# Attention with projection units between its matmuls: fourteen smaller units per chunk for seven, a division in turned blocks, and a first load in three parts

## The chip, the cores and the metric

The kernel runs on one core of a Trainium2 chip. The metric is the time of one execution in device microseconds (us); the median of three runs is taken. The engines are named as in the profile: PE is TensorE (PEld its weight loads), DVE VectorE, ACT ScalarE, POOL GpSimd, and SP the engine that issues all transfers here.

## What is computed

A transformer layer on x of 4 batches, 2048 tokens and 256 features, in float32: a layer norm, causal attention of 16 heads of 16 features with rotary position angles, then a second layer norm and a mixture of 8 experts of which each token takes 2.

```python
x = x + attention(layernorm(x), Wq, Wk, Wv, Wo, bo)
x = x + experts(layernorm(x), w1, b1, w2, b2, centroids, w_route)

def attention(x):                       # b=4, n=2048, 16 heads of 16
    q, k, v = x @ Wq.T, x @ Wk.T, x @ Wv.T          # split by head
    q, k = rope(q), rope(k)                         # t * cos + rot(t) * sin
    scores = einsum(q, k) / 16 + causal_mask
    return (softmax(scores) @ v) @ Wo.T + bo
```

The change lies in the attention, up to the stores of its output. Wo and the experts come after it and stay as they are.

## The kernel before

**Projection.** The 8192 tokens are 16 chunks of 512. For a chunk, x is normalised (`xn`), turned on PE (`xnT`), multiplied by the weights in three products each (a high and a low part of either side), and q and k are rotated: DVE multiplies by cosines and sines (`cosed`, `sined`), POOL or DVE adds, and the result is split in two parts. q and k parts go to `parts_dram`, v to `v_dram`, all by SP. The first five chunks (`AHEAD`) are projected before the attention, at one go; buffers alternate, so chunk 4 writes the buffers of chunk 2, and ACT's high part of chunk 4 waits till chunk 2's parts are stored (`q_high`).

**Attention.** A group is one batch and four heads; there are 16. A step is one chunk of queries (c) against one block of 128 keys (kb). It has two score tiles (two heads each, 128 keys x 2 x 512 queries at most), for each of which PE does two matmuls (L654) and ACT one exponential (L785); then PE does the four heads' outputs, eight matmuls (L674), into one of two accumulator banks. On the diagonal a tile is 512, 384, 256 or 128 queries wide and POOL masks it (L849). Score tiles go through a ring of three slots of two PSUM banks each. The order of the 640 steps is written by `step_order`: 40 a group, 24 full ones and 16 diagonal ones, the two kinds alternating where they can, and a group's last diagonal mixed with the next group's first steps. In PE's program step n stands as: second score tile of step n + 1, outputs of step n - 1, first score tile of step n + 2.

**Units.** The other eleven chunks are projected inside the attention, one a group in groups 0 to 10. The work of a chunk is cut into units which stand between the steps at fixed places (`UNIT_AT`: 4, 11, 13, 21, 23, 25, 32 of 40; place 4 is step 0 in the first group). A unit takes a slot of the ring like a score tile: `TURN` is eight transposes (L688), `Q_EVEN` to `K_ODD` six matmuls of 512 columns each (L590), `V_EARLY` and `V_LATE` twelve of 256 (L598). DVE reads the slot (L986 and L988 for the turn, L1003 and L1004 for q and k, L996 for v), and the slot is used again three entries of the ring later. A unit stood after the step's second group of score matmuls, so between the two score tiles of one step.

**End of a chunk of queries.** DVE copies the accumulator out (`o_copied`, L1012, which frees the bank), copies the sums beside the outputs (L1015), takes 128x512 reciprocals (L1017) and multiplies (L1021); SP stores the result. The accumulator has 32 rows a head: 16 outputs, and 16 copies of the sum.

**Start.** SP's program is in order: the first group's heads are loaded in two halves of 1024 tokens, the first after chunk 2's stores are issued, the second once chunk 3 is stored, with the x of chunk 5 issued behind it. PE's first unit, the turn of chunk 5, stands at step 0.

Of the kernel before, what the change touches and what calls it, by code (L numbers as in the profile page):

```python
# [14 lines left out]
P = 128  # L15
# [135 lines left out]
def qk_loads(heads, parts_dram, b, g, t=slice(0, N)):  # L151
    for to, picked, q in ((heads.q, QPART, 0), (heads.k, KPART, 1)):
        for side in range(SIDES):
            for r, part in enumerate(picked):
                row = side * ROWS + r * HD
                by_head = parts_dram[part, q, bass.ds(b, 1)].rearrange("o (d g j s) t -> s d (o g) j t", g=NG, j=PAIRS, s=SIDES)
                yield (to[row:row + HD, :, t].bitcast(F32),
                       by_head[side, :, bass.ds(g, 1), :, t].rearrange("d o j t -> d (o j) t"))


def load_heads(sp, heads, parts_dram, v_dram, b, g, loaded, blocks=slice(0, NKB)):
    for to, source in qk_loads(heads, parts_dram, b, g, slice(blocks.start * P, blocks.stop * P)):
# [87 lines left out]
def step_order():  # L250


    order, ending = [], []
# [5 lines left out]
    for g in range(GROUPS):  # L259
        full = [[(g, c, kb) for kb in range(c * TT)] for c in range(NC)]  # L260
        diagonal = [[(g, c, c * TT + t) for t in range(TT)] for c in range(NC)]
        if ending:
            alternate(ending, full[1])
        else:
            order.extend(full[1])
# [3 lines left out]
        alternate(diagonal[0], full[3][TT:])  # L269
        order.extend(full[3][2 * TT:])  # L270
# [5 lines left out]
TURN, Q_EVEN, Q_ODD, K_EVEN, K_ODD, V_EARLY, V_LATE = range(7)  # L276
UNIT_AT = {4: TURN, 11: Q_EVEN, 13: Q_ODD, 21: K_EVEN, 23: K_ODD, 25: V_EARLY, 32: V_LATE}
UNITS = len(UNIT_AT)
LATER = NCH - AHEAD

# [6 lines left out]
def ring_order(steps):  # L287
# [13 lines left out]
def attend(nc, ctx, kept, area, x, wqkv, cos, sin, head_mask, tri, ident_sb, bank, bounded, parts_dram, v_dram, att_dram,  # L301
# [9 lines left out]
    sums = area("b_sums", [P, CH])  # L311
# [91 lines left out]
    first_loaded = sem("b_first_loaded")  # L403
    scores_summed = sem("b_scores_summed")
# [56 lines left out]
    with nc.Block() as block:  # L461
        @block.sync
        def _(sp):
# [72 lines left out]
            for n in range(len(steps)):  # L536
# [18 lines left out]
                if at == 20 and g < LATER:  # L555
# [4 lines left out]
                if at == 34 and g < LATER:  # L560
                    sp.wait_ge(unit_read, g * UNITS + V_LATE + 1)
# [15 lines left out]
        def _(pe):  # L577
# [64 lines left out]
            def scores(m):  # L642

                g, c, kb = steps[m // 2]
                if m % 2 == 0 and first_of[g, c] == m // 2:
                    if g == 0 and c < 2:
                        pe.wait_ge(first_loaded, 16 * LOADS)
                    else:
                        pe.wait_ge(qkv_loaded[g % 2], 16 * LOADS * (g // 2 + 1))
# [29 lines left out]
            def unit(i, kind):  # L679

                j = i * UNITS + kind
                to = unit_slot(j)
                slot_free(ring_at[False, j])
                if kind == TURN:
                    pe.wait_ge(f_xn_ready, i + 1)
                    for k in range(KD):
                        for t in range(TT):
                            mm = pe.transpose(to[:, k, t * P:(t + 1) * P], xn[0][:, t, k * P:(k + 1) * P], ident_sb[:])  # L688
# [1043 lines left out]
```

## Time and profile before

| what | us |
|---|---|
| median of 3 runs | 1813.82 (1810.17 to 1814.42) |
| the profiled execution | 1811.88, of which span 1809.8 |
| PE, ACT, DVE, POOL busy | 1674.3, 1347.3, 973.2, 828.7 |
| projection of five chunks, till PE's first scores | 0 to 91 |
| from there to the first outputs | 91 to 123 |
| the rest of the first group | 123 to 190 |
| ten groups with units | 190 to 960 |
| five groups without, and the last chunk | 960 to 1290 |
| Wo and experts | 1304 to 1810 |

The busy time of PE is that of matmuls whose ends are modelled, so a PE that only just keeps pace with another engine looks busy too. How far apart two of its instructions start tells more, and the rows below give starts. The profiled execution and the median differ by 2 us.

### The profile page before, as it was taken

The numbers are of one execution on the slowest core, as the hardware profiler recorded it, in microseconds if no ns is written. First come the engines' busy times: TensorE is split into PE (matmuls) and PEld (weight loads), VectorE is DVE, ScalarE is ACT, GpSimd is POOL, SyncE is SP. The second block draws the span as 40 slices with busy tenths as digits, with TensorE's granted clock in tenths as the row PEclk, the third lists the DMA queues.
The fourth block names the chain that finished last, engine by engine and source line by source line (L and its number), as shares of the span: only waits on it lengthen the run. The fifth ranks groups of instructions, "written<-read, shape, count | busy, mean of one in ns | idle before, by whom it ended". The sixth has DMA issues, their size and how long they took to land. (4 is left out here: it accounts for less than half of the span.)

```text
span 1809.8 us, 32626 instructions
## 1 busy us (share of the span) xinstructions
PE 1674.3 (93%) x11815; PEld 879.9 (49%) x11815; DVE 973.2 (54%) x1825; ACT 1347.3 (74%) x1725; POOL 828.7 (46%) x835
## 2 busy tenths in 40 slices
PE   5649999999999999999999999999569999999998
PEld 4514333333333333333343333333258888888887
DVE  6714543444444454544533344333358887878787
ACT  3437888878888888888889999999555656555553
POOL 2604544444544444544444344333345555555552
PEclk9869999999999999999999999999889999999999
DMA  4895456373654727566274665160111212121201
GB/s 148 239 227 103 101 131 95 109 124 86 128 97 128 123 71 133 94 142 96 80 126 92 129 103 70 42 103 7 60 45 36 70 35 70 35 70 35 70 12 36
DMA packets 106674, 167.23 MB, mean 92 GB/s; under 512 B 11148, under 2 KB 72756, under 8 KB 98612
## 3 DMA queue, kind: packets, MB, share of 16 engines
q1 hardware_dynamic: 106548, 165.57, 42.3%
q8 instruction: 77, 1.26, 0.3%
q14 instruction: 49, 0.40, 0.1%
HBM read 98.41 MB, written 67.11 MB: 91 GB/s over the span
## 5 line engine op out<-in xcount | busy, mean ns | idle before, releaser
L785 ACT ACTIVATE b_probs<-bank 128x1024 f32<-128x1024 f32 (+3 forms) x1280 | 1034.9, 963 | 159.6 <-PE bank L654 157.8
L849 POOL TENSOR_TENSOR b_probs<-b_probs,b_tri 128x256 f32<-128x256 f32 x512 | 372.2, 740 | 607.5 <-ACT b_probs L785 607.4
L674 PE MATMUL bank<-b_probs,b_v 128*32 128x512 f32 (+3 forms) x5120 | 606.1, 546 | 3.4 <-POOL b_probs L849 3.4
L654 PE MATMUL bank<-b_q,b_k 48*128 48x512 f32 (+3 forms) x2560 | 515.3, 448 | 37.3 <-DVE a_xnT L988 13.2
L654 PEld LDWEIGHTS bank<-b_q,b_k 48*128 48x128 f32 x2560 | 229.5, 185 | 591.9 <-ACT b_probs L785 450.9
L1514 POOL TENSOR_TENSOR c_hid<-c_hid 128x512 fp32r<-128x512 f32 x128 | 165.2, 1292 | 195.5 <-ACT c_hid L1461 195.4
L1656 DVE SCALAR_TENSOR_TENSOR c_acc<-bank,c_gates,c_acc 128x256 f32<-128x256 f32 x448 | 191.5, 472 | 67.7 <-PE bank L1369 67.7
L1017 DVE RECIPROCAL b_sums<-b_sums 128x512 f32<-128x512 f32 x64 | 214.6, 3353 | 2.2
L1458 ACT ACTIVATE c_hid<-bank,c_b 128x512 f32<-128x512 f32 x128 | 88.2, 689 | 170.3 <-PE bank L1358 169.6
L1358 PE MATMUL bank<-c_xnT,c_w 128*128 128x512 f32 x768 | 203.9, 402 | 7.9 <-DVE c_xnT L1556 7.9
L1369 PE MATMUL bank<-c_w,c_hid 128*128 128x256 f32 x1536 | 209.1, 285 | 0.0
L1369 PEld LDWEIGHTS bank<-c_w,c_hid 128*128 128x128 f32 x1536 | 195.2, 188 | 10.1 <-issue 3.1
L1012 DVE COPY b_o<-bank 128x512 f32<-128x512 f32 x64 | 44.2, 691 | 274.8 <-PE bank L674 274.8
L674 PEld LDWEIGHTS bank<-b_probs,b_v 128*32 128x32 f32 x5120 | 101.3, 108 | 149.8 <-issue 122.9
L1358 PEld LDWEIGHTS bank<-c_xnT,c_w 128*128 128x128 f32 x768 | 137.4, 190 | 35.3 <-issue 7.0
L1003 DVE TENSOR_TENSOR a_cosed<-bank,cos_sb 128x512 f32<-128x512 f32 x44 | 30.4, 691 | 191.8 <-PE bank L590 191.8
L590 PE MATMUL bank<-a_xnT,a_w 128*128 128x512 f32 x384 | 106.8, 420 | 7.7 <-DVE a_gram L917 3.9
L590 PEld LDWEIGHTS bank<-a_xnT,a_w 128*128 128x128 f32 x384 | 70.9, 196 | 32.1 <-ACT b_probs L785 7.8
L1461 ACT CAST c_hid<-c_hid 128x512 fp32r<-128x512 f32 x128 | 79.4, 620 | 4.1
L1021 DVE TENSOR_TENSOR b_on<-b_o,b_sums 128x512 f32<-128x512 f32 x64 | 67.5, 1055 | 5.8 <-DMA att_dram<-b_on 3.6
L986 DVE CAST a_xnT<-bank 128x1024 fp32r<-128x1024 f32 x11 | 13.5, 1224 | 93.9 <-PE bank L688 93.9
L996 DVE COPY a_v<-bank 128x512 f32<-128x512 f32 x22 | 15.2, 691 | 83.1 <-PE bank L598 83.1
(131 smaller groups left out, 1234.5 us busy)
## 6 DMA issues: line engine op xcount, KB each, us to landing
parts_dram<-a_parts SPq DMA_DIRECT2D x64, 512.0 KB, 5.3
b_q<-parts_dram SPq DMA_DIRECT2D x90, 256.0 KB, 8.5
b_k<-parts_dram SPq DMA_DIRECT2D x90, 256.0 KB, 18.6
v_dram<-a_v SPq DMA_DIRECT2D x64, 256.0 KB, 3.2
b_v<-v_dram SPq DMA_DIRECT2D x15, 1024.0 KB, 24.9
a_x<-x SPq DMA_DIRECT2D x16, 512.0 KB, 5.4
att_dram<-b_on SPq DMA_DIRECT2D x256, 32.0 KB, 1.7
c_att_sb<-att_dram SPq DMA_DIRECT2D x16, 512.0 KB, 4.5
```

The lines of the kernel that those rows point to most:

```text
L590: mm = pe.matmul(to, w[a][:, k, t * P:(t + 1) * P], xnT[u][z][:, k, :], start=(k + i == 0), stop=(k == KD - 1 and i == 2))
L654: mm = pe.matmul(scores_slot(m)[:, side, off:CH], k_sb[g % 2][of, m % PAIRS, kb * P:(kb + 1) * P], q_sb[g % 2][of, m % PAIRS, c * CH + off ...
L674: mm = pe.matmul(bank[2 * HD * j:2 * HD * (j + 1), 6 + half[g, c], off:CH], v_heads[g % 2][:, kb, j, :], probs[(2 * n + j // 2) % PB][:, j ...
L785: nc.scalar.activation(probs[m % PB][:, :, off:CH], scores_slot(m)[:, :, off:CH], ACT.Exp, scale=1.0 / HD).then_inc(probs_ready, 1)
L849: nc.gpsimd.tensor_tensor(probs[m % PB][:, :, off:off + P], probs[m % PB][:, :, off:off + P], tri_sb[:], ALU.mult).then_inc(probs_masked, 1)
L1017: nc.vector.reciprocal(sums[:], sums[:]).then_inc(norm_step, 1)
L1358: mm = pe.matmul(bank[:, e % 2, :], w1_sb[a][:, k, e, :], xnT[u][z][:, k, :], start=(k + i == 0), stop=(k == KD - 1 and i == 2))
L1369: mm = pe.matmul(bank[:, Y_BANKS[m % 3], (t % 2) * D:(t % 2 + 1) * D], hid[a][:, e, t * P:(t + 1) * P], w2_sb[z][:, e, :], start=(i == 0), ...
L1458: nc.scalar.activation(hid32[e % HB][:], bank[:, e % 2, :], ACT.Gelu, bias=b1_sb[:, e:e + 1])\
L1461: nc.scalar.copy(hid[0][:, e, :], hid32[e % HB][:]).then_inc(hid_high, 1)
L1514: nc.gpsimd.tensor_tensor(hid[1][:, e, :], hid32[e % HB][:], hid[0][:, e, :].bitcast(F32), ALU.subtract).then_inc(hid_ready, 1)
L1656: ins = nc.vector.scalar_tensor_tensor(out=acc[u][:, t], in0=bank[:, Y_BANKS[m % 3], (t % 2) * D:(t % 2 + 1) * D], scalar=gates[u][:, t, e ...
```

## The change

1. **Units.** Fourteen for seven: the turn in two (four transposes each), each of q and k in four (six matmuls of 256 columns, half a chunk of tokens by 128 features), v in four (six matmuls of 256 columns). Each fills half of one bank or one bank of its slot. They stand at 2, 4, 6, 9, 11, 13, 18, 20, 22, 24, 29, 31, 33, 37 of 40, in the first group at 5, 7, 9, 12, 14, 17, 23, 25, ... 38, and in PE's program between a step's outputs and the two score tiles that follow (`RING_PLACE`).
2. **Division.** DVE turns the accumulator in blocks of 32x32 while it copies it out, so that a token's sum stands in its own row; it takes 128x16 reciprocals, multiplies 128x16x16 by them, and turns back.
3. **Start.** SP issues the first group's loads in three parts: queries and keys of chunks 0 and 1 before chunk 2's stores, queries of chunk 2 before chunk 3's stores, the rest where the second half was. The x of chunk 5 goes before the second part. In the first group the short chunk 0 alternates with chunk 1's full steps, so that eight steps need the first part alone. The check of the score bound (`bound`, three transposes and five small DVE operations) stands ahead of the steps.

```diff
+def load_heads(sp, heads, parts_dram, v_dram, b, g, loaded, queries=slice(0, NC), keys=slice(0, NC)):
...
@@ def step_order():
-        if ending:
+        if g == 0:
+            alternate(full[1], diagonal[0])
+        else:
             alternate(ending, full[1])
-        else:
-            order.extend(full[1])
         alternate(diagonal[1], full[2])
         order.extend(full[2][TT:])
         alternate(diagonal[2], full[3])
-        alternate(diagonal[0], full[3][TT:])
-        order.extend(full[3][2 * TT:])
+        if g == 0:
+            order.extend(full[3][TT:])
+        else:
+            alternate(diagonal[0], full[3][TT:])
+            order.extend(full[3][2 * TT:])
...
-UNIT_AT = {4: TURN, 11: Q_EVEN, 13: Q_ODD, 21: K_EVEN, 23: K_ODD, 25: V_EARLY, 32: V_LATE}
+TURN, Q, K, V = 0, 2, 6, 10
+FIRST_UNITS_AT = (5, 7, 9, 12, 14, 17, 23, 25, 27, 29, 31, 33, 35, 38)
+UNITS_AT = (2, 4, 6, 9, 11, 13, 18, 20, 22, 24, 29, 31, 33, 37)
+FIRST_Q_ROTATED_AT, Q_ROTATED_AT, K_ROTATED_AT = 20, 16, 36
+RING_PLACE = 1
...
@@ the loads on SP
+                if n == 2:
+                    all_stored(1)
+                    load_heads(sp, groups[0], parts_dram, v_dram, 0, 0, first_loaded, slice(0, 2), slice(0, 2))
                 if n == 3:
-                    all_stored(1)
-                    load_heads(sp, groups[0], parts_dram, v_dram, 0, 0, first_loaded, slice(0, NKB // 2))
+                    sp.wait_ge(xn_ready, done(n + 1))
+                    load_x(AHEAD, x_sb[0], f_x_loaded)
+                    all_stored(2)
+                    load_heads(sp, groups[0], parts_dram, v_dram, 0, 0, second_loaded, slice(2, 3), None)
                 if n == 4:
                     all_stored(3)
-                    load_heads(sp, groups[0], parts_dram, v_dram, 0, 0, groups[0].loaded, slice(NKB // 2, NKB))
+                    load_heads(sp, groups[0], parts_dram, v_dram, 0, 0, groups[0].loaded, slice(3, 4), slice(2, 4))
...
-                if n + 1 == AHEAD:
-                    sp.wait_ge(xn_ready, done(n))
-                    load_x(AHEAD, x_sb[0], f_x_loaded)
...
@@ the steps on PE
                 if n >= 1:
                     outputs(n - 1)
+                if RING_PLACE == 1 and unit_beside(n):
+                    unit(*unit_beside(n))
                 if n + 2 < len(steps):
                     scores(2 * n + 4)
-                i, at = place(n)
-                if at in UNIT_AT and i < LATER:
-                    unit(i, UNIT_AT[at])
...
@@ def normalise(z):
-                nc.vector.tensor_copy(o_sb[k][:], bank[:, 6 + half[g, c], :]).then_inc(o_copied, 1)
+                nc.vector.transpose(o_sb[k][:], bank[:, 6 + half[g, c], :]).then_inc(o_copied, 1)
                 dve.wait_ge(o_copied, z + 1)
-                nc.vector.stream_shuffle(sums[:], o_sb[k][:], [HD + r % HD for r in range(2 * HD)]).then_inc(norm_step, 1)
+                by_token = o_sb[k][:].rearrange("p (b r) -> p b r", r=2 * HD)
+                nc.vector.reciprocal(sums[:].unsqueeze(2), by_token[:, :, HD:HD + 1]).then_inc(norm_step, 1)
                 dve.wait_ge(norm_step, 2 * z + 1)
-                nc.vector.reciprocal(sums[:], sums[:]).then_inc(norm_step, 1)
+                nc.vector.tensor_tensor(by_token[:, :, 0:HD], by_token[:, :, 0:HD],
+                                        sums[:].unsqueeze(2).to_broadcast([P, CH // (2 * HD), HD]), ALU.mult)\
+                  .then_inc(norm_step, 1)
                 dve.wait_ge(norm_step, 2 * z + 2)
                 if z >= 2:
                     dve.wait_ge(o_stored[k], 16 * JH * (z // 2))
-                nc.vector.tensor_tensor(o_norm[k][:], o_sb[k][:], sums[:], ALU.mult).then_inc(o_ready, 1)
+                nc.vector.transpose(o_norm[k][:], o_sb[k][:]).then_inc(o_ready, 1)
```

On PE, at place 11 of the fifth group (L654 are score matmuls, L674 outputs, L590 a unit of q), before:

```order
L654 MATMUL bank<-b_q_114,b_k_115 128x256 x4
L674 MATMUL bank<-b_probs_121,b_v_116 32x384 x2
L674 MATMUL bank<-b_probs_122,b_v_116 32x384 x2
L654 MATMUL bank<-b_q_114,b_k_115 128x512 x2
L590 MATMUL bank<-a_xnT_136,a_w_128 128x512
L590 MATMUL bank<-a_xnT_137,a_w_128 128x512
L590 MATMUL bank<-a_xnT_136,a_w_129 128x512
L590 MATMUL bank<-a_xnT_136,a_w_128 128x512
L590 MATMUL bank<-a_xnT_137,a_w_128 128x512
L590 MATMUL bank<-a_xnT_136,a_w_129 128x512
L654 MATMUL bank<-b_q_114,b_k_115 128x512 x2
```

and the same place of the same group now (L679 scores, L699 outputs, L611 a unit of q):

```order
L679 MATMUL bank<-b_q_114,b_k_115 128x256 x4
L699 MATMUL bank<-b_probs_121,b_v_116 32x384 x2
L699 MATMUL bank<-b_probs_122,b_v_116 32x384 x2
L611 MATMUL bank<-a_xnT_136,a_w_128 128x256
L611 MATMUL bank<-a_xnT_137,a_w_128 128x256
L611 MATMUL bank<-a_xnT_136,a_w_129 128x256
L611 MATMUL bank<-a_xnT_136,a_w_128 128x256
L611 MATMUL bank<-a_xnT_137,a_w_128 128x256
L611 MATMUL bank<-a_xnT_136,a_w_129 128x256
L679 MATMUL bank<-b_q_114,b_k_115 128x512 x4
```

The unit has the same six matmuls at half the columns, and it no longer stands between the two score tiles of a step: four score matmuls in a row follow it.

On SP, from the stores of chunk 2's q and k (`a_parts_151` and `152`, buffer 0) to the load of the x of chunk 5 (`b_q_114`, `b_k_115`, `b_v_116` are the first group's heads, `a_v_156` and `a_parts_153`, `154` chunk 3), before:

```order
L476 DMA parts_dram<-a_parts_151 128x2x512 x2
L476 DMA parts_dram<-a_parts_152 128x2x512 x2
L163 DMA b_q_114<-parts_dram 16x2x1024 x6
L163 DMA b_k_115<-parts_dram 16x2x1024 x6
L164 DMA b_v_116<-v_dram 128x1024
L470 DMA v_dram<-a_v_156 512x1x128 x4
L476 DMA parts_dram<-a_parts_153 128x2x512 x2
L476 DMA parts_dram<-a_parts_154 128x2x512 x2
L163 DMA b_q_114<-parts_dram 16x2x1024 x6
L163 DMA b_k_115<-parts_dram 16x2x1024 x6
L164 DMA b_v_116<-v_dram 128x1024
L465 DMA a_x_132<-x 128x4x256
```

and the same stretch now (L166 and L169 loads of heads, L489 and L495 stores, L484 the load of x):

```order
L166 DMA b_q_114<-parts_dram 16x2x1024 x6
L166 DMA b_k_115<-parts_dram 16x2x1024 x6
L169 DMA b_v_116<-v_dram 128x1024
L489 DMA v_dram<-a_v_155 512x1x128 x4
L495 DMA parts_dram<-a_parts_151 128x2x512 x2
L495 DMA parts_dram<-a_parts_152 128x2x512 x2
L484 DMA a_x_132<-x 128x4x256
L166 DMA b_q_114<-parts_dram 16x2x512 x6
L489 DMA v_dram<-a_v_156 512x1x128 x4
L495 DMA parts_dram<-a_parts_153 128x2x512 x2
L495 DMA parts_dram<-a_parts_154 128x2x512 x2
L166 DMA b_q_114<-parts_dram 16x2x512 x6
```

The thirteen loads of the first part now stand ahead of chunk 2's eight stores, and the load of x ahead of chunk 3's.

## Rows read from the trace of the kernel before

**Rows 1.** Stage windows: start:end, us, busy PE, PEld, DVE, ACT, POOL, PEclk, DMA, GB/s.

```profile
91.00:123.00 32.00, 5.63 (x20) 3.26 (x20) 3.75 (x14) 5.97 (x6) 1.02 (x1) 0.50 1.00 268
```

**Rows 2.** The same windows of L785 (the exponentials) alone: ACT busy and count.

```profile
189.99:959.72 769.73, 651.52 (x801) 0.99 0.55 110
959.72:1282.58 322.86, 318.05 (x401) 0.99 0.44 74
```

**Rows 3.** Timeline of PE at a v unit: start, us, operation, count, idle before.

```profile
405.95 0.74 PE L654 MATMUL bank<-b_q,b_k 48*128 48x512 f32 x4
...
407.62 0.58 PE L654 MATMUL bank<-b_q,b_k 48*128 48x256 f32 x4
...
410.90 1.70 PE L598 MATMUL bank<-a_w,a_xnT 128*128 128x256 f32 x12
412.53 0.33 PE L654 MATMUL bank<-b_q,b_k 48*128 48x128 f32 x2
...
417.23 1.07 PE L674 MATMUL bank<-b_probs,b_v 128*32 128x512 f32 x8
...
419.06 1.07 PE L674 MATMUL bank<-b_probs,b_v 128*32 128x512 f32 x8
```

**Rows 4.** Timeline of PE at a turn unit.

```profile
432.29 1.09 PE L688 MATMUL bank<-ident_sb,a_xn 128*128 128x128 f32 x8
...
435.96 0.49 PE L654 MATMUL bank<-b_q,b_k 48*128 48x512 f32 x2 [1.32 <-DVE a_xnT L988]
```

**Rows 5.** Timeline of PE at a unit of q.

```profile
445.17 0.49 PE L654 MATMUL bank<-b_q,b_k 48*128 48x512 f32 x2
445.59 1.65 PE L590 MATMUL bank<-a_xnT,a_w 128*128 128x512 f32 x6
447.17 0.49 PE L654 MATMUL bank<-b_q,b_k 48*128 48x512 f32 x2
```

**Rows 6.** The page's groups: count, busy us and mean ns, idle before.

```profile
L590 PEld LDWEIGHTS bank<-a_xnT,a_w 128*128 128x128 f32 x384 | 70.9, 196 | 32.1 <-ACT b_probs L785 7.8
```

**Rows 7.** Timeline of the start: PE.

```profile
91.00 1.65 PE L654 MATMUL bank<-b_q,b_k 48*128 48x512 f32 x6 [10.86 <-DMA b_v<-v_dram]
...
120.60 1.94 PE L688 MATMUL bank<-ident_sb,a_xn 128*128 128x128 f32 x8 [24.64 <-DVE a_xn L976]
...
123.20 1.08 PE L674 MATMUL bank<-b_probs,b_v 128*32 128x512 f32 x4
```

**Rows 8.** The same: DVE's statistics of the x of chunk 5.

```profile
115.91 1.41 DVE L959 BATCH_NORM_STATS2 f_stats<-a_x 128x6 f32<-128x256 f32 x4 [33.10 <-DMA a_x<-x]
```

**Rows 9.** Timeline of SP at the start: issue times.

```profile
55.41 4.34 SPq L476 DMA_DIRECT2D parts_dram<-a_parts  x4
...
73.46 4.26 SPq L163 DMA_DIRECT2D b_q<-parts_dram  x6
...
99.31 2.67 SPq L163 DMA_DIRECT2D b_q<-parts_dram  x6
...
105.55 0.43 SPq L465 DMA_DIRECT2D a_x<-x  x1
...
124.19 2.67 SPq L163 DMA_DIRECT2D b_q<-parts_dram  x6
```

**Rows 10.** Transfers of the first 200 us: count, KB each, median us to landing.

```profile
parts_dram<-a_parts SPq DMA_DIRECT2D x24, 512.0 KB, 5.2
...
b_v<-v_dram SPq DMA_DIRECT2D x1, 1024.0 KB, 24.9
```

**Rows 11.** Timeline of ACT before its first exponential (L744: high parts of chunk 4).

```profile
80.64 1.04 ACT L744 CAST a_parts<-a_rot 128x1024 fp32r<-128x1024 f32 x1 [3.35 <-DVE a_rot L906]
...
86.58 1.04 ACT L744 CAST a_parts<-a_rot 128x1024 fp32r<-128x1024 f32 x1 [3.92 <-POOL a_rot L808]
```

**Rows 12.** Timeline of the last division.

```profile
1290.14 0.69 DVE L1012 COPY b_o<-bank 128x512 f32<-128x512 f32 x1 [8.74 <-PE bank L674]
...
1295.73 1.73 SPq L523 DMA_DIRECT2D att_dram<-b_on  x4
```

More of the change, by code:

```diff
@@ L273, in step_order, with unit_beside @@
     return order
-TURN, Q_EVEN, Q_ODD, K_EVEN, K_ODD, V_EARLY, V_LATE = range(7)
-UNIT_AT = {4: TURN, 11: Q_EVEN, 13: Q_ODD, 21: K_EVEN, 23: K_ODD, 25: V_EARLY, 32: V_LATE}
-UNITS = len(UNIT_AT)
-LATER = NCH - AHEAD
+TURN, Q, K, V = 0, 2, 6, 10
+UNITS = 14
+FIRST_UNITS_AT = (5, 7, 9, 12, 14, 17, 23, 25, 27, 29, 31, 33, 35, 38)
+UNITS_AT = (2, 4, 6, 9, 11, 13, 18, 20, 22, 24, 29, 31, 33, 37)
+FIRST_Q_ROTATED_AT, Q_ROTATED_AT, K_ROTATED_AT = 20, 16, 36
+LATER = NCH - AHEAD
+RING_PLACE = 1
+def unit_beside(n):
+    i, at = place(n)
+    table = FIRST_UNITS_AT if i == 0 else UNITS_AT
+    return (i, table.index(at)) if i < LATER and at in table else None
 def place(n):
@@ L291, in ring_order @@
     for n in range(len(steps)):
-        for m in (2 * n + 3, 2 * n + 4):
-            if m < 2 * len(steps):
-                ring.append((True, m))
-        i, at = place(n)
-        if at in UNIT_AT and i < LATER:
-            ring.append((False, i * UNITS + UNIT_AT[at]))
+        entries = [(True, 2 * n + 3), (True, 2 * n + 4)]
+        if unit_beside(n):
+            i, kind = unit_beside(n)
+            entries.insert(RING_PLACE, (False, i * UNITS + kind))
+        ring.extend(entry for entry in entries if not entry[0] or entry[1] < 2 * len(steps))
     return ring
@@ L699, in _ @@
             scores(2)
+            pe.wait_ge(gram_step, 4)
+            pe.wait_ge(v_ready, done(AHEAD - 1))
+            for j in range(3):
+                mm = pe.transpose(bank[0:1, 7, j * P:(j + 1) * P], limits[:, j:j + 1], ident_sb[:])
+            mm.then_inc(limits_turned, 1)
             for n in range(len(steps)):
@@ L704, in _ @@
                     outputs(n - 1)
+                if RING_PLACE == 1 and unit_beside(n):
+                    unit(*unit_beside(n))
                 if n + 2 < len(steps):
                     scores(2 * n + 4)
-                i, at = place(n)
-                if at in UNIT_AT and i < LATER:
-                    unit(i, UNIT_AT[at])
-                if i == 0 and at == 6:
-                    pe.wait_ge(gram_step, 4)
-                    pe.wait_ge(v_ready, done(AHEAD - 1))
-                    for j in range(3):
-                        mm = pe.transpose(bank[0:1, 7, j * P:(j + 1) * P], limits[:, j:j + 1], ident_sb[:])
-                    mm.then_inc(limits_turned, 1)
+                if RING_PLACE == 2 and unit_beside(n):
+                    unit(*unit_beside(n))
             outputs(len(steps) - 1)
@@ L1028, in _ @@
                 i, at = place(n)
-                if at in UNIT_AT and i < LATER:
-                    unit(i, UNIT_AT[at])
-                if i == 0 and at == 6:
-                    bound()
+                if unit_beside(n):
+                    unit(*unit_beside(n))
                 if at == 33 and i + 1 < LATER:
```

106 lines of the change are left out of this document (58 added, 48 removed).

## The prediction

> **What bounds the kernel now.** I read the windows by stage first. Between the first scores at 91 us and the first outputs at 123 PE is busy 5.63 of 32 us, at a granted clock of 0.50 (the 1.2 GHz level), while the transfers use their engines fully [rows 1]. The timeline names the cause: PE has its first scores at 91.00, when the first group's loads land, does ten matmuls, and then waits 24.64 us for the normalised x of chunk 5, because its first unit stands at step 0 [rows 7]. That x is the load that SP issues at 105.55, behind the second half of the heads, and DVE starts on it at 115.91 [rows 8, 9]. So the order of SP's queue sets the start.
>
> Next the windows of the exponentials alone [rows 2]. Groups with units: 800 exponentials, which are 400 steps or ten groups, in 769.7 us, 77.0 a group, ACT busy 65.2 of it. Groups without: 400 in 322.9, 64.6 a group, ACT busy 98.5%. So without units ACT is the bound, and the units add 12.4 us a group. Whether that is PE's work or waiting is read from starts. A full step costs PE 1.67 us where nothing holds it (405.95 to 407.62), but 1.83 where it must wait for a slot that ACT frees (417.23 to 419.06) [rows 3]. So PE without units has 0.16 us of room a full step, 3.9 over the 24 of a group, and its own need is about 59.7: the 63.6 that ACT is busy in such a group (318.05 / 5), less 3.9.
>
> What the seven units cost PE: a v unit 1.63 us (410.90 to 412.53) [rows 3]; a unit of q or k 1.58 (445.59 to 447.17) [rows 5]; the turn 1.02, its busy time less 0.07 of modelled end, and then 1.32 idle until DVE has read its slot [rows 4]. Each also parts the two score tiles of a step: alone a tile takes 0.42 (445.17 to 445.59) [rows 5], in a pair about 0.335 (the pair is 1.67 less the outputs' 1.0), so 0.18 a unit. Sum: 4 x 1.58 + 2 x 1.63 + 1.02 + 1.32 + 7 x 0.18 = 13.2. With 59.7 that is 72.9; the other 4.1 of the 77.0 is PE waiting for ACT although PE is late over the whole group: large units in few places make PE late at one place and leave it waiting at another.
>
> **The change part by part.** *Units.* The columns of a chunk are the same. Six of twelve 256-column matmuls take 1.63 - 6 x 0.12 = 0.91 us (twelve in 1.63, of which some 0.2 is filling and draining). The halved q and k units have that same form, so twelve units cost 10.9. The turn in two is 2 x (0.51 + 0.07) = 1.2. Together 12.1. The pairs of score tiles stay whole, so 7 x 0.18 goes. DVE reads half a turn in two operations of 512 columns, 0.69 each (as the copy of that form) [rows 12], 1.6 with the waits between; PE comes back for the slot after a pair of tiles and one outputs, 0.67 + 1.0. So the 1.32 goes too. PE's need becomes 59.7 + 12.1 = 71.8. Of the 4.1 of waiting, between nothing and all stays; since a unit of 0.9 now stands at 14 of 40 places, mostly two or three steps apart, while a full step gives back 0.16, I take 0.6: 72.4 a group, 4.6 less, 46 in ten groups. Bounds: all the waiting stays, 75.9, 11 us in all; none stays and the need is 0.8 lower than I sum it, 71.0, 60 us.
>
> The rule that speaks against halves is that of weight loads. A load takes 196 ns by the mean [rows 6], the 256-column matmul in the unit comes every 0.12 us [rows 3], so the loads run beside the matmuls. The Trainium skill's page "TensorE: Matmul & The Clock Gate", Part 3, The mechanism, has it that a weight load overlaps matmuls in flight only when the row group differs; these are all of 128 rows, and the trace disagrees. What it would do here is a rival below.
>
> *Division.* Now DVE takes 5.6 us from the accumulator's end to the store's issue [rows 12]. The turned form is two block turns of 128x512, one reciprocal of 16 columns and one product of 256. No row shows a block turn. Its lower bound is the copy of the same shape, 0.69 [rows 12]; its upper bound is the reciprocal of that shape, what is left of the 5.6 after copy, shuffle and product of about 0.7 each, some 3.4. I take 0.75, since it is a move like the copy. The product is half a copy's columns, 0.4, the reciprocal 0.2, so 2.1 to 2.3 in all. The Trainium skill's "VectorE: DVE Perf Modes", The three transpose paths, gives 311 ns for 128x128 in bf16, which as an estimate is 1.24 us for 512 columns; by it the division takes 3.2 and the sum below rises by 1 us. In the steps the division is hidden behind PE either way: after a chunk of queries ends, the next unit follows two steps later, and DVE is due some 4.9 us after that end (two steps of 1.67, the unit's 0.9, the 1.67 till PE wants the slot, less DVE's own 1.0). Only the last division lies on the path: 3.4 us gained (bounds 0 with the long turn, 3.6).
>
> *Start.* Chunk 1's last store is issued by 59.75 and lands 5.2 later [rows 9, 10], at about 65. The first part's thirteen loads go out there instead of at 73.46 [rows 9]. The second thirteen with x behind them took from 99.31 to 115.91 [rows 8, 9], 15 without the x, so the first part lands at about 80. But chunk 2's eight stores (3 MB) now stand behind these loads. At the 268 GB/s of that stretch [rows 1] they take up to 12 us, at the pace of full transfers 8: stored at 88 to 92. ACT's high part of chunk 4's q, at 80.64 now [rows 11], waits for them. From there to the end of ACT's last cast it is 7.0 us (80.64 to 87.62) [rows 11], and the table load and the two exponentials of step 0 take some 3.5 more (an estimate; a wide exponential is half of the 1.83 in [rows 3]): first outputs at about 99 to 102, where they begin at 123.20 now [rows 7]. x of chunk 5 lands by then, and its turn, one step on, waits a us or two. That is 22 us earlier.
>
> The second part (queries of chunk 2) lands some 6 us after chunk 2 is stored and is wanted eight steps later; the third lands by about 118, and is wanted some 30 us after the start. Both hidden. But the second group's loads keep their place: they are issued at 124.19 and the last lands 24.9 after its issue about seven us on, 156 [rows 9, 10]. The first group's stores of output are queued behind them, and the third division (place 30) needs the first store's buffer. With the start 22 us earlier that place comes at about 150, so DVE waits some 6 us, holds the slot of the next unit, and PE waits with it. So 22 - 6 = 16, with bounds of 7 (stores late, two such waits) and 27 (neither).
>
> The sum, against the profiled execution's own 1811.9 (2 under the median): 1811.9 - 16 - 46 - 3.4 = **1746**. Bounds: 1811.9 - 7 - 11 - 0 = 1794 and 1811.9 - 27 - 60 - 3.6 = 1721.
>
> **The rivals.** *Start alone:* the units win nothing, because each of the seven more fills and drains anew (0.2) and all the waiting for ACT stays. For it: seven times 0.2 is 1.4 a group; against: the broken pairs cost as much now. 1811.9 - 19 - (0 to 11), about 1787.
>
> *Weight loads come into the open:* by the page's rule above, the 24 more loads of a chunk would each hold PE. As a mechanism of this kernel that is 24 x 0.196 [rows 6] = 4.7 us a group, 47 in ten, which takes back what the units gain: 1793. Against it stands the 0.12 us of [rows 3].
>
> *Units alone:* the start does not move, because the stores that now stand behind the loads hold ACT as long as the x held PE. For it: transfers are the bound of that stretch [rows 1], and their bytes are the same. Against: only chunk 2's stores are wanted there. 1811.9 - 46 - 3.4 = 1762.
>
> *Slower:* the block turn is the long kind. With T for one turn the division is 2T + 0.7; beyond 4.9 us each us is lost at the three places a group where a unit follows two steps behind, 33 in eleven groups. It eats the gain of 66 at a division of 6.9, T = 3.1; at 3.4 it is 1746 + 86 + 3 = 1835. For it there is only that the operation is not in the trace; the two moves of that shape take 0.7.
>
> **How the numbers follow.** Both parts as summed 0.70, start alone 0.12, units alone 0.09, weight loads 0.02, slower 0.04, more than 1721 allows 0.03. The likeliest gives 1746, its own range 1721 to 1794. The range of 8 in 10 must take in units alone (1762) and, from start alone, its better half: 1718 to 1790. Within 0.3% of the time before, 5.4 us, is about what a measurement of this kernel can't tell from no change; of the cases only mixtures of the last two fall there, 0.03. Slower by more: 0.05. Faster by more: 0.92.
>
> **What would show it.** The windows of exponentials should be 72 to 73 us a group with units and unchanged without; the units' matmuls 0.12 us apart, and four score matmuls in a row behind each; no idle time of PE behind a turn. Block turns of about 0.75 us, a last division of 2.3. First outputs at 99 to 102; a wait of DVE for a store of output near 150, with PE idle behind it. Groups of 75 or more would prove the waiting for ACT wrong, weight loads idle for 0.1 or more inside a unit the page's rule right, a first cast of chunk 4 after 95 the order of the stores.

## The result, and the profile after

The changed kernel takes **1768.97 us** (median of 4 runs, 1767.59 to 1769.32) against 1814.12 before in the same job: a ratio of 0.975, 95% interval 0.974 to 0.977. It is 45 us faster; forecast were 66 (1746, range 1718 to 1790).

Where the 42.3 us between the two profiled spans (1809.8 and 1767.5) came from is read off the ends of the outputs: step 36, where the first group ends, then every fortieth step up to 636, the last but three.

| stretch | before | after | difference | forecast |
|---|---|---|---|---|
| to the end of step 36 | 194.45 | 177.26 | -17.2 | -16 |
| ten groups with units | 769.7 | 750.75 | -19.0 | -46 |
| five groups without | 322.6 | 318.9 | -3.7 | 0 |
| to the next stage's first cast | 17.5 | 14.1 | -3.4 | -3.4 |
| the rest | 505.5 | 506.5 | +1.0 | 0 |

The windows of the exponentials alone, as [rows 2], after (ten groups, then the rest):

```profile
177.26:928.01 750.75, 651.44 (x802) 1.00 0.56 113
928.01:1250.20 322.19, 318.16 (x404) 1.00 0.46 80
```

75.1 us a group, where 72.4 was forecast. ACT's work has not changed; what stands beside it has shrunk from 11.8 us a group to 9.9.

**The start.** Timelines of PE, ACT and SP, as [rows 7, 11, 9]:

```profile
97.24 2.62 PE L679 MATMUL bank<-b_q,b_k 48*128 48x512 f32 x6 [6.41 <-ACT b_probs L810]
99.79 1.93 PE L699 MATMUL bank<-b_probs,b_v 128*32 128x512 f32 x8
...
87.86 1.05 ACT L769 CAST a_parts<-a_rot 128x1024 fp32r<-128x1024 f32 x1 [10.47 <-DMA parts_dram<-a_parts]
...
63.98 2.68 SPq L166 DMA_DIRECT2D b_q<-parts_dram  x6
...
81.58 1.22 SPq L484 DMA_DIRECT2D a_x<-x  x1
```

The first loads go out at 63.98 and not 73.46. ACT's cast of chunk 4 waits 10.47 us for chunk 2's stores and runs at 87.86 (forecast 88 to 92); the first outputs begin at 99.79 (forecast 99 to 102). What the early start ran into is at 150 to 160. DVE, PE, and the windows by engine (PEclk is the third figure from the end):

```profile
156.13 0.71 DVE L1049 STREAM_TRANSPOSE b_on<-b_o 128x512 f32<-128x512 f32 x1 [3.60 <-DMA att_dram<-b_on]
...
157.21 1.22 PE L679 MATMUL bank<-b_q,b_k 48*128 48x512 f32 x4 [3.09 <-DVE a_v L1030]
158.36 1.93 PE L699 MATMUL bank<-b_probs,b_v 128*32 128x512 f32 x8
...
155.00:160.00 5.00, 2.79 (x12) 0.70 (x12) 1.02 (x2) 1.94 (x2) 0.00 (x0) 0.57 0.48 180
160.00:165.00 5.00, 5.00 (x34) 2.47 (x30) 2.28 (x10) 2.36 (x3) 0.66 (x1) 0.74 0.00 0
```

The second block turn of the third division waits 3.60 us for a store of output, DVE reads the v unit only then, and PE is idle for 3.09. Behind that the granted clock is at its lower level, 0.50 (1.2 GHz), until about 162.6: eight outputs of 512 columns take 1.93 there and 1.07 elsewhere.

**A group.** PE's timeline at the second turn half (place 4; a place is (n + 4) mod 40) and behind a chunk's last, 128-column outputs (place 27):

```profile
408.48 0.61 PE L679 MATMUL bank<-b_q,b_k 48*128 48x128 f32 x4
409.03 0.64 PE L699 MATMUL bank<-b_probs,b_v 128*32 128x256 f32 x8
410.06 0.73 PE L679 MATMUL bank<-b_q,b_k 48*128 48x512 f32 x4 [0.39 <-DVE a_xnT L1013]
...
411.72 0.98 PE L611 MATMUL bank<-a_xnT,a_w 128*128 128x256 f32 x6
412.63 0.73 PE L679 MATMUL bank<-b_q,b_k 48*128 48x512 f32 x4
413.29 0.43 PE L699 MATMUL bank<-b_probs,b_v 128*32 128x128 f32 x8
...
427.96 0.43 PE L699 MATMUL bank<-b_probs,b_v 128*32 128x128 f32 x8
428.31 0.50 PE L679 MATMUL bank<-b_q,b_k 48*128 48x512 f32 x2
429.08 0.51 PE L679 MATMUL bank<-b_q,b_k 48*128 48x512 f32 x2 [0.27 <-ACT b_probs L810]
429.52 1.06 PE L699 MATMUL bank<-b_probs,b_v 128*32 128x512 f32 x8
```

Starts tell more than busy times here, because the modelled ends cover part of a wait. A pair of wide tiles takes 0.66 from start to next start (412.63 to the outputs at 413.29). From 428.31 to 429.52 it takes 1.21: 0.54 of waiting for a slot that ACT has not read, of which the row shows 0.27. Where a start-to-start of groups 2 to 9 is over 0.04 longer than that form needs unheld, I count the excess as waiting; per group:

| | scores and outputs | units | waiting | sum |
|---|---|---|---|---|
| after | 58.70 | 12.03 | 4.35 | 75.08 |
| other places (experiment 2) | 58.70 | 12.05 | 2.06 | 72.81 |
| between the two tiles (experiment 3) | 58.70 | 12.23 | 5.24 | 76.17 |
| long division (experiment 1) | 58.69 | 12.01 | 5.97 | 76.67 |

The third row has its parted pairs (14 x 0.18) under waiting, since the tiles count there by what they take in a pair.

Of the 4.35, 1.02 stands behind the turn halves: 0.38 at place 2, 0.18 at 4 and 0.46 at 5. In each of the groups 2 to 9 DVE's read of the turn (L1013) ends only the wait at place 5; those at 2 and 4 are ended by ACT. The other 3.33 is for ACT too: 0.53 or 0.54 each at places 15, 27 and 35, 0.37 at 7, the rest at 0.17 to 0.23 on steps behind those and at 8, 28 and 37. So ACT is waited for 3.89 a group, DVE 0.46.

**The division.** The last one, as [rows 12]:

```profile
1250.27 0.72 DVE L1038 STREAM_TRANSPOSE b_o<-bank 128x512 f32<-128x512 f32 x1 [12.13 <-PE bank L699]
1251.02 0.25 DVE L1041 RECIPROCAL b_sums<-b_o 128x16 f32<-128x16 f32 x1
1251.31 0.42 DVE L1043 TENSOR_TENSOR b_o<-b_o,b_sums 128x256 f32<-128x256 f32 x1
1251.77 0.71 DVE L1049 STREAM_TRANSPOSE b_on<-b_o 128x512 f32<-128x512 f32 x1
1252.51 1.73 SPq L544 DMA_DIRECT2D att_dram<-b_on  x4
```

2.24 us from start to store (forecast 2.1 to 2.3).

### The profile page after: what moved, and what is told of

The parts are those of the page before. It is cut to its first block and busy times, and to the rows that moved or that the text cites. A ratio compares the mean times of both kernels' runs of the same rounds, so it can differ in the third digit from the quotient of the medians.

```text
span 1767.5 us, 33285 instructions
## 1 busy us (share of the span) xinstructions
PE 1657.9 (94%) x12079; PEld 886.8 (50%) x12079; DVE 785.6 (44%) x1893; ACT 1347.1 (76%) x1725; POOL 827.8 (47%) x835
## 5 line engine op out<-in xcount | busy, mean ns | idle before, releaser
L699 PE MATMUL bank<-b_probs,b_v 128*32 128x512 f32 (+3 forms) x5120 | 602.2, 542 | 1.1 <-POOL b_probs L874 1.1
L679 PE MATMUL bank<-b_q,b_k 48*128 48x512 f32 (+3 forms) x2560 | 481.4, 434 | 32.8 <-ACT b_probs L810 21.1
L679 PEld LDWEIGHTS bank<-b_q,b_k 48*128 48x128 f32 x2560 | 214.9, 184 | 454.9 <-ACT b_probs L810 275.4
L1038 DVE STREAM_TRANSPOSE b_o<-bank 128x512 f32<-128x512 f32 x64 | 45.9, 717 | 334.4 <-PE bank L699 334.4
L699 PEld LDWEIGHTS bank<-b_probs,b_v 128*32 128x32 f32 x5120 | 100.8, 108 | 164.8 <-issue 126.9
L1021 DVE TENSOR_TENSOR a_cosed<-bank,cos_sb 128x256 f32<-128x256 f32 x88 | 37.3, 424 | 273.6 <-PE bank L611 273.6
L611 PEld LDWEIGHTS bank<-a_xnT,a_w 128*128 128x128 f32 x648 | 90.4, 190 | 78.4 <-ACT b_probs L810 65.7
L611 PE MATMUL bank<-a_xnT,a_w 128*128 128x256 f32 (+1 forms) x648 | 116.9, 319 | 7.4 <-DVE a_xnT L915 3.8
L1030 DVE COPY a_v<-bank 128x256 f32<-128x256 f32 x44 | 18.6, 424 | 120.2 <-PE bank L619 120.2
L619 PEld LDWEIGHTS bank<-a_w,a_xnT 128*128 128x128 f32 x384 | 49.5, 191 | 31.1 <-ACT b_probs L810 30.7
L619 PE MATMUL bank<-a_w,a_xnT 128*128 128x256 f32 x384 | 58.7, 295 | 0.0
L1352 PE MATMUL bank<-c_wo,c_att 128*128 128x256 f32 x384 | 53.8, 292 | 2.9 <-POOL c_att L1530 2.9
```

The costliest lines, as they stand in the source:

```text
L619: mm = pe.matmul(to, xnT[u][a][:, k, t * P:(t + 1) * P], w[z][:, k, 2 * D:3 * D], start=(k + i == 0), stop=(k == KD - 1 and i == 2))
L679: mm = pe.matmul(scores_slot(m)[:, side, off:CH], k_sb[g % 2][of, m % PAIRS, kb * P:(kb + 1) * P], q_sb[g % 2][of, m % PAIRS, c * CH + off ...
L699: mm = pe.matmul(bank[2 * HD * j:2 * HD * (j + 1), 6 + half[g, c], off:CH], v_heads[g % 2][:, kb, j, :], probs[(2 * n + j // 2) % PB][:, j ...
```

## The experiments

The theory: what a group costs above PE's own 70.7 is PE waiting for slots at places that the units leave bare, so it moves with the places. Rivals: 75 is what fourteen units cost; or DVE's division held the slots and its shortening made the gain. Each ratio is to the kernel before in the same job; that kernel took 1811.0 to 1814.1 in the four jobs, so a difference of times from two jobs is good to some 3 us.

**1. One part undone.** Seven units back (table of seven, `RING_PLACE = 2`, whole turn, 512-column q and k units, v by twos):

```diff
-UNITS = 14
+UNITS = 7
-FIRST_UNITS_AT = (5, 7, 9, 12, 14, 17, 23, 25, 27, 29, 31, 33, 35, 38)
-UNITS_AT = (2, 4, 6, 9, 11, 13, 18, 20, 22, 24, 29, 31, 33, 37)
+FIRST_UNITS_AT = (5, 11, 13, 21, 23, 25, 32)
+UNITS_AT = (4, 11, 13, 21, 23, 25, 32)
-RING_PLACE = 1
+RING_PLACE = 2
...
```

> The changed kernel with the seven large units of before, behind the second score tile, at the old places (in the first group the turn at place 5); start and division stay. Waiting theory (what a group costs above PE's own need is PE waiting for slots at places that the units leave bare): groups with units come back to about 76.4 us from 75.1, so 1769 + 10 x 1.3 = 1782, up to 1788 if the single long groups of before come back too. Rival (the shorter division gave the groups their gain, the smaller units nothing): 1769 to 1772.

Measured 1786.68, ratio 0.986 (0.983 to 0.989). Five groups take 76.5 to 76.6, the others 77.7 to 78.9. So the units gave 17.7, and the long groups of before are theirs (experiment 5). The 17.7 is 23.0 in the ten groups (773.8 against 750.75), some 8 of them the long groups, less 4.9 in the first group: with seven units it ends at 172.41 and not 177.26, where DVE waits 1.9 us for the store and PE not at all (with the store moved up, experiment 4, fourteen units end it at 171.10).

The old division:

```diff
...
-nc.vector.transpose(o_sb[k][:], bank[:, 6 + half[g, c], :])
+nc.vector.tensor_copy(o_sb[k][:], bank[:, 6 + half[g, c], :])
...
+nc.vector.stream_shuffle(sums[:], o_sb[k][:], [HD + r % HD for r in range(2 * HD)])
...
-nc.vector.reciprocal(sums[:].unsqueeze(2), by_token[:, :, HD:HD + 1])
+nc.vector.reciprocal(sums[:], sums[:])
-nc.vector.tensor_tensor(by_token[:, :, 0:HD], by_token[:, :, 0:HD], ...)
...
-nc.vector.transpose(o_norm[k][:], o_sb[k][:])
+nc.vector.tensor_tensor(o_norm[k][:], o_sb[k][:], sums[:], ALU.mult)
```

> The changed kernel with copy, shuffle, reciprocal of 512 columns and product in place of the block turns. Waiting theory: the groups with units stay within 0.5 of 75.1, the group in which DVE splits the last weights goes from 63.9 back to about 66.8, the tail is 3.3 longer: 1769 + 3 + 3.3 + (0 to 5) = 1775 to 1780. Rival (the long division held the units' slots, and that was the waiting): about 1.9 more a group, 1794.

Measured 1796.95, ratio 0.992 (0.990 to 0.995): 28 us, near the rival's 1794. Nine of the ten groups take 76.7 (the last 75.6), the first group is 5.4 longer, group 13 takes 68.3 in place of 63.9. So my expectation was wrong: the prediction's sentence that the division is hidden in the steps, which it worked out for 2.3 and 3.2 us, does not hold for the long one. Where it shows, timelines of PE, DVE and POOL:

```profile
331.11 0.73 PE L679 MATMUL bank<-b_q,b_k 48*128 48x512 f32 x4 [1.03 <-DVE a_v L1030]
...
328.26 2.45 DVE L1046 TENSOR_TENSOR b_on<-b_o,b_sums 128x512 f32<-128x512 f32 x1
...
327.79 2.38 POOL L863 TENSOR_TENSOR a_parts<-a_rot,a_parts 128x1024 fp32r<-128x1024 f32 x1
```

DVE reads the unit at place 37 late, and the score tile that wants its slot waits: the division at place 35 takes 7.3 us there (copy at 323.36 to product's end at 330.7), not 5.6, since its product takes 2.45 beside POOL's subtraction (327.79 to 330.17) and 0.69 alone. In starts, PE loses 1.1 at place 38 and 0.43 at 10.

The old order of SP's queue (heads in two halves, x behind the second):

```diff
-                if n == 2:
+                if n == 3:
                     all_stored(1)
                     load_heads(..., first_loaded, slice(0, 2), slice(0, 2))
-                if n == 3:
-                    sp.wait_ge(xn_ready, done(n + 1))
-                    load_x(AHEAD, x_sb[0], f_x_loaded)
-                    all_stored(2)
-                    load_heads(..., second_loaded, slice(2, 3), None)
                 if n == 4:
                     all_stored(3)
-                    load_heads(..., groups[0].loaded, slice(3, 4), slice(2, 4))
+                    load_heads(..., groups[0].loaded, slice(2, 4), slice(2, 4))
...
+                if n + 1 == AHEAD:
+                    sp.wait_ge(xn_ready, done(n))
+                    load_x(AHEAD, x_sb[0], f_x_loaded)
...
```

> The changed kernel with SP's old queue at the start: the first group's heads in two halves, x of chunk 5 behind the second; units and division stay. Theory of the prediction: first outputs at about 123 instead of 100, the wait of DVE for a store near 150 gone, so 16 to 18 us more: 1785 to 1787. Rival (the start was paid by the order of the first group's steps and the later first turn, not by SP's order): under 1775.

Measured 1783.08, ratio 0.985 (0.982 to 0.987): 14.1 us, a little under the 16 to 18 expected. Its first outputs come at 96.4, not 123, since the first turn now stands a step later, but PE then stops as before:

```profile
96.44 1.93 PE L695 MATMUL bank<-b_probs,b_v 128*32 128x512 f32 x8
120.95 1.09 PE L708 MATMUL bank<-ident_sb,a_xn 128*128 128x128 f32 x4 [22.58 <-DVE a_xn L997]
```

Step 36 ends at 191.29. So SP's order is worth 14 of the 17.2; the other 3.2 (194.45 to 191.29) is left to the rest of the change.

**2. The places.** All of them, and the turn halves alone:

```diff
-UNITS_AT = (2, 4, 6, 9, 11, 13, 18, 20, 22, 24, 29, 31, 33, 37)
+UNITS_AT = (1, 5, 7, 8, 12, 14, 16, 19, 24, 26, 27, 34, 35, 39)   # places
+UNITS_AT = (1, 5, 6, 9, 11, 13, 18, 20, 22, 24, 29, 31, 33, 37)   # turns
```

> The changed kernel with the same fourteen units at other places of groups 1 to 10: the turn halves at 1 and 5 and not 2 and 4, and units at 7, 12, 14, 16, 27, 34 and 35 among others, where PE now waits behind the 128-column outputs. Waiting theory: about 2.2 us less a group (1.0 behind the turn halves, the rest of the waits for ACT), 73 to 73.5, so 1744 to 1750. Rival (75.1 is PE's own need with fourteen units, each filling and draining anew): same time, 1766 to 1772.

> The changed kernel with only the two turn halves of groups 1 to 10 moved, from places 2 and 4 to 1 and 5; the other twelve units where the change has them. The starts in the changed kernel give 1.02 us a group of waiting behind the two halves (0.38 at place 2, 0.18 at 4, 0.46 at 5). Waiting theory: that goes, 74.1 a group, 1769 - 10 = 1759. Rival (the gain of the other places came from the twelve q, k and v units alone, and the turn only moves its wait): 1767 to 1771.

Measured: all places 1747.07, ratio 0.964 (0.962 to 0.967), every group 72.8 to 72.9; the turn halves alone 1760.84, ratio 0.971 (0.968 to 0.974), groups 74.0 to 74.2. Both as the theory had them, the rivals are out: with the same fourteen units, 22 us come from where they stand. PE's waits in the ten groups (engine, line, releaser: us, times, longest), after and then with the other places:

```profile
PE bank L679 <- ACT b_probs L810: 8.3, 30, 0.3
PE bank L679 <- DVE a_xnT L1013: 3.9, 10, 0.4
```

```profile
PE bank L679 <- ACT b_probs L810: 2.9, 10, 0.3
```

Of three idle stretches a group behind narrow outputs one is left, the one behind a turn half is gone.

**3. Ahead of a pair of score tiles, or between its two tiles.** The changed kernel with the line below, which parts the pair that follows; and the seven large units of experiment 1 without it.

```diff
-RING_PLACE = 1
+RING_PLACE = 2
```

> The changed kernel with the fourteen units behind the second score tile instead of ahead of it, places and sizes unchanged, so each parts a pair of tiles. Theory of the prediction: a parted pair costs PE 0.18 to 0.2, fourteen times 2.5 to 2.8 a group, of which the waits behind the 128-column outputs swallow at most half: groups of 76.3 to 77.9, 1781 to 1797. Rival (only size and place in the group count): 75 a group, 1767 to 1771.

> The changed kernel with the seven large units of before, at their old places, but between outputs and second tile, so that pairs stay whole. Theory (a parted pair costs 0.2, of which the waits swallow half, as with fourteen units): seven times 0.1, groups of 76 in place of 76.5 (long ones apart), 1780 to 1783. Rival (a large unit ahead of the second tile leaves ACT without work for longer, and takes the 0.2 back): 1786 to 1793.

Fourteen parted pairs: 1779.92, ratio 0.983 (0.980 to 0.985), groups 76.2, just under the range. Its timeline shows the price:

```profile
413.61 0.49 PE L679 MATMUL bank<-b_q,b_k 48*128 48x512 f32 x2
414.03 0.98 PE L611 MATMUL bank<-a_xnT,a_w 128*128 128x256 f32 x6
414.94 0.49 PE L679 MATMUL bank<-b_q,b_k 48*128 48x512 f32 x2
415.36 0.42 PE L699 MATMUL bank<-b_probs,b_v 128*32 128x128 f32 x8
```

A tile alone takes 0.42 (413.61 to 414.03, 414.94 to 415.36), two 0.84 against 0.66 in a pair: 0.18, as forecast. Of 14 x 0.18 = 2.5 a group 1.1 reach the time, because PE waits less elsewhere. The seven large units with whole pairs: 1786.00, ratio 0.985 (0.983 to 0.987), the rival's time, but by another way: three groups take 75.9, 0.6 less, as the theory has it, and seven take 78.0. Two such groups, and PE and the clock behind the turn in the second:

```profile
328.03:403.99 75.96, 73.23 (x538) 27.99 (x538) 24.27 (x41) 64.05 (x82) 36.19 (x41) 1.00 0.57 113
403.99:482.01 78.02, 75.55 (x539) 28.39 (x538) 24.61 (x41) 64.36 (x82) 36.19 (x41) 0.96 0.53 108
...
412.30 0.73 PE L679 MATMUL bank<-b_q,b_k 48*128 48x512 f32 x4 [1.64 <-DVE a_xnT L1013]
...
411.00:413.00 2.00, 0.70 (x8) 0.34 (x11) 1.22 (x1) 0.16 (x1) 0.89 (x2) 1.00 0.00 0
413.00:415.00 2.00, 2.00 (x12) 0.62 (x12) 0.00 (x0) 1.77 (x2) 0.00 (x0) 0.59 0.00 0
415.00:417.00 2.00, 2.00 (x16) 0.70 (x12) 0.65 (x1) 1.68 (x2) 0.58 (x1) 0.50 0.04 8
```

PE is idle for 1.64 us behind the whole turn, and then the granted clock is 0.50, the 1.2 GHz level, until about 420.2.

**4. The store.** Ahead of the second group's loads; then the same with the other places.

```diff
             all_stored(AHEAD - 1)
+            store_chunk(0)
             load_heads(sp, groups[1], parts_dram, v_dram, 0, 1, groups[1].loaded)
...
-                if at == 19:
+                if at == 19 and g >= 1:
                     store_chunk(NC * g)
```

> The changed kernel with the store of the first finished chunk issued on SP ahead of the second group's loads and not behind them; nothing else is moved. Theory of the prediction: the third division no longer waits for that store, DVE frees the unit's slot in time, the two gaps of ACT near 154 and 160 (3.6 and 2.7 us) go: 1769 - 6 = 1763. Rival (the wait there is for the second group's loads or for x, which share the transfers): same, 1767 to 1771.

> The changed kernel with the other places (turn halves at 1 and 5, units also at 7, 14, 16, 27, 34, 35, 39) and the first store ahead of the second group's loads. If both savings stand on different stretches they add: 1747 - 6 = 1741. If the wait near 154 is not the store's: 1747.

Measured 1764.04, ratio 0.973 (0.971 to 0.977), step 36 at 171.10 and not 177.26: 6.2 earlier, the store's wait with the slow clock behind it; 4.9 of it in the median. Together 1740.95, ratio 0.960 (0.958 to 0.963), 6.1 under the places alone: the two add, and this version beats both kernels.

**5. The whole turn, the long division at near places, the start alone.** The turn in one unit at place 2, read by DVE in two operations of 1024 columns:

```diff
...
-UNITS = 14
+UNITS = 13
-UNITS_AT = (2, 4, 6, 9, 11, 13, 18, 20, 22, 24, 29, 31, 33, 37)
+UNITS_AT = (2, 6, 9, 11, 13, 18, 20, 22, 24, 29, 31, 33, 37)
...
+                    for k in range(KD):
                         for t in range(TT):
...
-                    nc.vector.tensor_copy(xnT[0][0][:, kind], of).then_inc(f_xnT_high, 1)
+                    nc.vector.tensor_copy(xnT[0][0][:], unit_slot(j)).then_inc(f_xnT_high, 1)
...
```

> The changed kernel with the turn in one unit of eight transposes at place 2 (5 in the first group), the other twelve units unchanged. Theory of waiting: 1.02 of work and some 1.4 of waiting in place of 1.17 and 1.02, so groups of 75.3, 1771. Theory of the clock (in three groups of the kernel before the granted clock falls to 0.50 behind the 1.3 us of idle that follow the whole turn, and those groups are 1.0 to 2.4 longer): some groups of 76 to 78, 1774 to 1782.

Measured 1774.51, ratio 0.979 (0.977 to 0.981): nine groups 75.3, one 76.8, the first group 3.3 longer (DVE waits 4.7 us for the store there, and the clock is at 0.50 for 10.2 us behind it and not 6.8). In the one long group the clock falls behind the 1.36 us that PE waits for DVE, in the others it does not. So both theories hold, the clock's in one group of ten.

The other places of experiment 2 with the old division of experiment 1:

> The kernel with the other places (units also at 7, 8, 16, 27 and 35, right behind the divisions) and the old division of copy, shuffle, reciprocal and product. Theory (DVE's division holds the slot of the unit behind it): a division of 5.6 us has some 2.2 us of room where the unit stands in the same step and one step more at 16, so it is 3.4 late three times and 1.8 once, 12 us a group: 84 to 87 from 72.8, with the first group and the tail 1870 to 1900, slower than the kernel before. Rival (places decide and the division is hidden, as the prediction put it): 1747 + 3.4 + 3 = 1753.

Measured 1967.97 (two runs), ratio 1.086 (1.083 to 1.089), groups of 91.9 to 97.8: slower than before, by more than the theory had. PE, and windows of the stretch (PEclk as above):

```profile
292.86 0.98 PE L611 MATMUL bank<-a_xnT,a_w 128*128 128x256 f32 x6 [3.26 <-DVE a_sined L1022]
...
290.00:293.00 3.00, 0.14 (x1) 0.14 (x2) 2.77 (x4) 0.00 (x0) 0.00 (x0) 1.00 0.01 1
293.00:296.00 3.00, 3.00 (x18) 1.33 (x18) 0.76 (x2) 1.50 (x2) 0.62 (x1) 0.63 0.67 138
296.00:299.00 3.00, 3.00 (x16) 0.70 (x12) 0.00 (x0) 1.60 (x3) 0.81 (x2) 0.50 0.98 117
```

The lateness per division is about as worked out (by starts 3.3, 2.5, 3.2 and 3.2 at places 8, 17, 28 and 36, 12.1 in all). What was left out is that the clock falls behind this idle time: the wide outputs after that at 8, 28 and 36 are 0.87 longer on the average. PE's time above its need is 23.1 a group (93.8 less 70.7).

The kernel before with the new start alone (the changed kernel with the first two edits of experiment 1 together):

> The kernel before with only the new start (SP's order, order of the first group's steps, first turn a step later); seven units at their places behind the second tile, and the old division. Theory of the prediction (the start is a stretch of its own): 1812.5 - 17 = 1796. Rival (with the long division the first group gives some of it back, as with fourteen units, where that group took 5.4 more): about 1801.

Measured 1795.30, ratio 0.991 (0.988 to 0.993), 15.7 under the kernel before of its job: the theory's number. The rival has a point all the same: the first group ends at 176.25, 3.8 later than with the short division (172.41).

## Why the prediction was right and where its size was off

**Start: right, in part by luck.** -16 forecast, -17.2 measured, and 15.7 for the start alone. The order of the stores behind the loads, the times at 88 and 100, and a wait for a store near 150 came as worked out; experiment 4 shows that the store alone makes that wait. But the 6 us that it was to cost were to be DVE's wait: that was 3.6, PE was idle for 3.09, and the 6.2 that experiment 4 gives back are only made up by the lower clock behind it, which no term held.

**Units: the mechanism right, one term mis-sized.** PE's need was summed to 71.8 and is 70.7. The failing step is "I take 0.6" for the waiting, on the ground that a unit stands at 14 of 40 places and a full step gives back only 0.16: 4.35 stayed, 3.89 of it for ACT. That is nearly all of the 4.1, the case of the bound of 75.9; the group takes 75.1 because the need was summed 1.1 too high. So in ten groups the waiting missed by 37 us, and by luck the need took back 11. The reckoning took full steps alone. A step with 128-column outputs takes PE 0.66 + 0.36 = 1.02 (412.63 to 413.65), while the two exponentials that it hands on keep ACT for some 1.8 (the step of 1.83 in [rows 3]); there no unit stood. Moved places take the waiting to 2.06 and the group to 72.8, the forecast's 72.4 within 0.4. "So the 1.32 goes too" failed in part: at place 4 the tiles and outputs that follow are of 128 and 256 columns, 0.55 (408.48 to 409.03, 0.18 of it waiting for ACT) and 0.57 unheld, less than DVE's two reads of 0.69; 0.46 of waiting for DVE stays. With what PE waits for ACT behind both halves it is 1.02, and moving them gave 0.9 of it back (74.2). "Groups of 75 or more would prove the waiting for ACT wrong" was the right sign: they take 75.1, and it is the size of the waiting that was wrong.

**Division: duration right, reach wrong.** 2.24 as forecast. But it reaches into the steps in two ways. The five groups without units were to stay; group 13, in which DVE also splits the last weights, went from 66.8 to 63.9 and group 12 from 64.5 to 63.8. Before, POOL and PE in group 13:

```profile
1121.22 5.34 POOL L849 TENSOR_TENSOR b_probs<-b_probs,b_tri 128x256 f32<-128x256 f32 x4 [9.11 <-ACT b_probs L785]
...
1125.01 1.06 PE L674 MATMUL bank<-b_probs,b_v 128*32 128x512 f32 x8 [1.54 <-POOL b_probs L849]
```

Behind the long division DVE splits the weights till 1125.2, beside POOL's masks: four take 5.34 where two take 1.44, PE waits 1.54 for them, and the clock is at 0.50 from 1126.7 to 1130.1. Behind the short one the splits end at 1083.9, before the masks begin at 1084.3. The kernels of the experiments with the old division have the long group 13 too (68.3, 68.2, 65.3), all with the short one have 63.9. And the new units depend on it. From the start alone (1795) the short division gives 9 (1787), the units then 18 (1769); but with the long division the same fourteen units give nothing (1797). The prediction's "due 4.9 us after that end" was the right kind of bound; the long division, 5.6 alone and 7.3 beside POOL's work, breaks it; the short one keeps it.

**The rivals.** *Start alone*, 1787 for no gain of the units, is out: they gave 17.7. *Units alone* is out by the start. *Weight loads in the open* is out: a unit of six 256-column matmuls takes 0.905 from its start to the next (411.72 to 412.63), while six loads of 190 ns one after the other (the group of L611, PEld, below) would be 1.14. The sentence of the Trainium skill's "TensorE: Matmul & The Clock Gate", Part 3, The mechanism, by which a load overlaps matmuls in flight only when the row group differs, does not hold for these loads of 128 rows: the trace after disagrees with it as that of before did.

```profile
L611 PEld LDWEIGHTS bank<-a_xnT,a_w 128*128 128x128 f32 x648 | 90.4, 190 | 78.4 <-ACT b_probs L810 65.7
L1038 DVE STREAM_TRANSPOSE b_o<-bank 128x512 f32<-128x512 f32 x64 | 45.9, 717 | 334.4 <-PE bank L699 334.4
```

*Slower*, through a long block turn, is out: 717 ns by the mean, near the copy's 0.69. The prediction's estimate of 1.24, from the 311 ns for 128x128 in bf16 of the Trainium skill's "VectorE: DVE Perf Modes", The three transpose paths, was too long for these turns. What a long division would have done to units right behind it, experiment 5 shows.

**The clock, which no term held.** Three of the ten groups before were long (77.55, 78.88 and 77.70 against 76.5), and the windows show why (the long group, the next, and two stretches in the long one):

```profile
348.52:427.40 78.88, 77.08 (x539) 28.98 (x538) 35.76 (x45) 65.41 (x82) 36.42 (x41) 0.96 0.55 113
427.40:503.90 76.50, 74.60 (x539) 28.65 (x538) 35.92 (x45) 65.14 (x82) 35.96 (x41) 1.00 0.54 111
...
357.00:359.00 2.00, 1.91 (x14) 0.74 (x14) 0.04 (x1) 1.02 (x1) 0.00 (x0) 0.92 0.00 0
359.00:361.00 2.00, 2.00 (x16) 0.70 (x12) 0.69 (x1) 1.76 (x2) 0.66 (x1) 0.50 0.00 0
```

So of the 19.0 that the groups gained, 4.6 (1.05 + 2.38 + 1.2) is the clock that no longer falls behind the turn, and 14.4 is the 1.44 a group that the forecast had at 4.6 (there with the long groups in its 77.0). Why the clock falls in some groups and not in others with the same wait stays open.

## What to carry to other kernels

Where two engines share a ring of few slots, the sum of an engine's work is only a lower bound: go through the places where the other work is narrow, and put the spare pieces there. Before calling a long operation hidden, look for who is queued behind it, and price it with what else runs then, not where it stands alone. Undo each part by itself: the parts here were worth 18, 28 and 14, more than the whole, since two of them only work together.

## What the hardware showed that was not expected

Idle time of PE of 1.3 to 3.3 us can cost more than itself: the granted clock was 0.50 for 3 to 7 us behind it, up to 17 where one wait came upon another (experiment 5's slow kernel), and eight outputs of 512 columns took 1.93 in place of 1.07. In the ten groups with units it fell at 3 of 10 waits of 1.31 to 1.33 us in the kernel before, at 5 of 10 with seven units (experiment 1), at 1 of 10 of 1.36 with the whole turn and at 7 of 10 of 1.64 with seven units and whole pairs; in the slow kernel at 6 of 10 of 2.4 and at all 30 of 3.1 to 3.3.

DVE's product of two operands in SBUF took 0.69 us alone (the last one before) and 2.45 beside POOL's subtraction of 128x1024, in nine of ten groups of the kernel with the old division; the short product took 0.42 alone and 1.25 beside POOL's rotation, in nine groups of the changed kernel. The Trainium skill's "SBUF — State Buffer", Who interferes with whom, says that a DVE instruction with two SBUF inputs contends with a GpSimd one that reads SBUF, that the shared ports are an exclusive lock, and that the order of issue decides who blocks; the trace agrees, since the extra 1.8 us is about the 1.9 for which the subtraction still ran.
